# A feed-forward group's up product with the hidden units on the partitions

## The chip, the cores and the metric

The kernel runs on one core of a Trainium2 chip. The metric is the device time of one execution in microseconds; the median of three runs stands for a kernel. Engines are named as the profile names them: PE is TensorE (PEld its weight loads), DVE is VectorE, ACT is ScalarE, POOL is GpSimd, SP is SyncE, which here issues the DMAs.

## The reference, cut to what matters

There are 8 sequences of 64 image tokens and 128 text tokens, 1536 tokens of 256 numbers in all. The change touches only the last part, the feed-forward layer:

```python
def _absmean_core(W):
    gamma = jnp.mean(jnp.abs(W)) + EPS
    Ws = W / gamma
    return jnp.sign(Ws) * jnp.minimum(jnp.round(jnp.abs(Ws)), 1.0)   # -1, 0 or 1
...
def _L0_ffn_ref(x, W_fc, ln_w, ln_b, W_proj):
    h = jnp.einsum('btd,hd->bth', x, absmean(W_fc))      # 256 -> 1024
    h = jax.nn.gelu(h, approximate=False)
    h = layernorm(h, ln_w, ln_b)                         # over the 1024
    return jnp.einsum('bth,dh->btd', h, absmean(W_proj)) # 1024 -> 256
...
h = h + _L0_attn_ref(_layernorm(h), ...)
h = h + _L0_ffn_ref(_layernorm(h), ...)
```

## The kernel before

**Tiles.** The 1536 tokens are 12 tiles of 128, in three groups of four; `GROUP_ORDER` takes the two text groups first (s = 0 and 1 in the code, "first" and "second") and the image group last (s = 2). Pairs of tiles (`pair` 0 to 5) go through the second normalisation together. Every engine has its own program, written out by hand, and runs it strictly in that order; semaphores tie the engines together. `bank_uses()` says which of the eight PSUM banks holds what, in the order in which PE claims them, and `claim` makes PE wait until what a bank held before was read.

**Feed-forward part, per group.** `second_norm` takes each token's mean and variance on DVE. POOL subtracts the mean (`xn`) and raises the variance to the power -1/2 (`norm_rstd`). PE transposes `xn` (`transpose_x2`, four 128x128 pieces per pair); ACT copies the result rounded (`x2_hi`) and DVE the rest (`x2_lo`), since each product is taken on a high and a low part. `up` takes one tile of tokens as the stationary operand and streams 2 x 512 hidden units past it, eight matmuls of 512 columns, so that `g` has tokens on the partitions and 1024 hidden units along the row. ACT applies `gelu` with the scale `norm_rstd`, one number per partition. `g_statistics` takes mean and variance of each row of `g` on DVE (two BATCH_NORM_STATS2 of 512 and one aggregate). The down product sums over hidden units, so PE transposes `g` (`gT_pair(s, i)`: eight 128x128 transposes, four per chunk of 128 hidden units), ACT writes `gT_hi` with the scale `ln_w` (`g_hi`) and DVE `gT_lo` (`g_lo`). `down(s, i)` is 16 matmuls of 256 columns into one bank. The mean is not subtracted from `g`: `rows` holds what a mean of one adds to the output, `shift_h2` and `subtract_mean` on POOL bring it into `h` (for the last group `subtract_last_mean` on DVE does), and `finish` on DVE multiplies the down product by `g_rstd` and adds `h`. SP stores each tile as its `finish` ends.

**Order around the change.** PE (lines 708 to 740) interleaves: the up product of the second group with the transposes of the first, the up product of the image group with the transposes of the second and the down products of the first, then the transposes of the image group with the down products of the second, then the last four down products. DVE (lines 1273 to 1293) follows `STATISTICS_AFTER`, a table that says after which `g_lo` which `g_statistics` comes. ACT stands at lines 877 to 902, POOL at 1003 to 1015.

**Earlier in the program** PE makes 18 products `("qkv", m, c, group)` (m is V, then K, then Q). DVE takes the statistics of the three products of one m and c, POOL the power -1/2, DVE a slope and a shift (`qkv_affine`, `qkv_affine_end`), and ACT the three sigmoids. PE's product Q, 0, first goes into the bank that K, 0, first held, and so waits until ACT has read that one. `gram` is made later from the sigmoids of V; ACT scales it after the sigmoids of Q, 0, and PE's `mix_text` needs it.

Of the kernel before, what the change touches and what calls it, by code (L numbers as in the profile page):

```python
# [47 lines left out]
STATISTICS_AFTER = (((3,), (4,), (), (5,)), ((6, 7), (8,), (9,), (10,)), ((11,), (), (), ()))  # L48
# [6 lines left out]
def bank_uses():  # L55
# [90 lines left out]
    for i in range(GROUP_TILES):  # L146
        gT(second, i)
# [9 lines left out]
    for i in range(GROUP_TILES):  # L157
        use(("down", GROUP_TILES * image + i), (6, 7, 4, 5)[i])
# [3 lines left out]
def block(  # L162
# [6 lines left out]
    with ExitStack() as ctx:  # L169
# [41 lines left out]
        w_qkv_hi, _, _ = place("w_qkv_hi", [P, DIM_CHUNKS, 3 * DIM], fp32r)  # L211
        w_qkv_lo, _, _ = place("w_qkv_lo", [P, DIM_CHUNKS, 3 * DIM], fp32r)
        w_up, _, _ = place("w_up", [P, DIM_CHUNKS * HIDDEN])
        w_down, _, _ = place("w_down", [P, HIDDEN_CHUNKS * DIM])
        up_sign, _, _ = place("up_sign", [P, DIM_CHUNKS * HIDDEN], fp32r)
        down_sign, _, _ = place("down_sign", [P, HIDDEN_CHUNKS * DIM], fp32r)
        up_abs, _, _ = place("up_abs", [P, DIM_CHUNKS * HIDDEN], fp32, at_x2T)
        down_abs, _, _ = place("down_abs", [P, HIDDEN_CHUNKS * DIM], fp32, at_xn)
        squares, _, _ = place("squares", [P, P + HALF])
# [27 lines left out]
        g_var, _, _ = place("g_var", [P, TILES])  # L247
        g_rstd, _, _ = place("g_rstd", [P, TILES])
# [82 lines left out]
        g_var_ready, g_rstd_ready = sem("g_var_ready"), sem("g_rstd_ready")  # L331
        gT_hi_ready, gT_lo_ready = sem("gT_hi_ready"), sem("gT_lo_ready")
# [10 lines left out]
        def was_read(what):  # L343
# [30 lines left out]
            return final_ready, place_of(at[0]) + 1  # L374
# [11 lines left out]
        def _(sp):  # L386
# [33 lines left out]
            for n, t in enumerate(final_order):  # L420
# [6 lines left out]
        def _(pe):  # L427
# [168 lines left out]

            def gT(s, c):
# [3 lines left out]
            def down_pairs(s, i, c):  # L601
                w = down_sign[:, DIM * c:DIM * (c + 1)]
                at = slice(P * i, P * (i + 1))
                return [(gT_hi[s % 2][:, c, at], w), (gT_lo[s % 2][:, c, at], w)]

            def down(s, i):
# [3 lines left out]
                matmuls(bank[:, 0:DIM], [p for c in range(HIDDEN_CHUNKS) for p in down_pairs(s, i, c)])\  # L610
# [68 lines left out]
            matmuls(ffn_rows, [(row_weights[:, c, :], down_sign[:, DIM * c:DIM * (c + 1)])  # L679
# [49 lines left out]
            for i in range(GROUP_TILES):  # L729
                gT_pair(1, i)  # L730
# [13 lines left out]
        def _(act):  # L744
# [66 lines left out]

            def g_hi(s, i):
# [537 lines left out]
```

## Time and profile before

| | us |
|---|---|
| median of three runs | 127.13 (126.97 to 127.23) |
| the profiled execution, its own time | 127.07 |
| its span, first to last instruction | 125.3 |
| PE busy | 121.2 |
| DVE busy | 97.2 |
| ACT busy | 73.2 |
| POOL busy | 57.7 |

The span is 1.77 us shorter than that execution's own time; what lies around it is the start and the end of the program. Busy shares are means over the whole span; the timelines give the starts of single instructions, and from them comes the spacing of one piece of work to the next. The ends of matmuls in the trace are modelled, so the spacing of starts is used for PE.

### The profile page before, as it was taken

The page shows a single profiled execution, that of the slowest core. Times are in us where ns is not written, and L with a number is a line of the kernel's source. Part 1 is how long each engine was busy: PE and PEld are TensorE (multiplying, and loading weights), DVE is VectorE, ACT ScalarE, POOL GpSimd, SP SyncE. Part 2 cuts the span into 40 slices and gives each one's busy share as a digit, 9 for nine tenths or more (in the row PEclk, how much of TensorE's full clock was granted, in tenths as well). Part 3 has the DMA queues.
Part 4 walks back from the last instruction along what each step waited for, and adds up shares of the span by engine and source line. Part 5 has one row for each costly group of instructions (what it writes and reads, how often), then busy time and mean ns, then how long its engine had stood idle before and what let it go on. Part 6 is the DMA issues. An engine that isn't in the chain of part 4 may idle for free.

```text
span 125.3 us, 2541 instructions
## 1 busy us (share of the span) xinstructions
PE 121.2 (97%) x966; PEld 106.0 (85%) x966; DVE 97.2 (78%) x237; ACT 73.2 (58%) x115; POOL 57.7 (46%) x81
## 2 busy tenths in 40 slices
PE   7998999999999999999999999999999999999991
PEld 7976887888888797889987778888899899999990
DVE  0028698998969985769899999998899959995621
ACT  4001949999999367798247568886944647440000
POOL 1004303012110537179859999598939896300000
PEclk9999999999999999999999999999999999999999
DMA  4999993012000030000000000000001111012212
GB/s 124 297 391 399 409 415 137 5 40 46 0 0 3 5 83 6 0 0 5 0 0 0 0 0 8 0 3 0 5 0 42 42 42 31 16 55 71 84 50 81
DMA packets 4620, 9.06 MB, mean 72 GB/s; under 512 B 640, under 2 KB 2688, under 8 KB 4352
## 3 DMA queue, kind: packets, MB, share of 16 engines
q1 hardware_dynamic: 4608, 8.90, 20.3%
q8 instruction: 8, 0.13, 0.5%
q14 instruction: 4, 0.03, 0.1%
HBM read 6.80 MB, written 1.57 MB: 67 GB/s over the span
## 4 chain that ended last, share of the span: by engine, by line
PE 88%; DMA 7%; SPq 2%; DVE 0%; issue 0%; DVEq 0%
PE psum L436 20%; PE psum L496 18%; PE psum L442 11%; PE psum L585 9%; PE psum L594 9%; DMA embed<-embed_in 7%; PE psum L624 3%; PE psum L564 3%; PE psum L538 3%; PE psum L569 3%; PE psum L451 2%; PE psum L565 2%; PE psum L463 2%; PE psum L514 2%; SPq L388 1%; PE psum L523 1%
## 5 line engine op out<-in xcount | busy, mean ns | idle before, releaser
L436 PE MATMUL psum<-down_sign,gT_hi 128*128 128x256 f32 x96 | 23.6, 286 | 0.0
L436 PE MATMUL psum<-down_sign,gT_lo 128*128 128x256 f32 x96 | 23.3, 283 | 0.0
L814 ACT ACTIVATE gT_hi<-psum,columns 128x512 fp32r<-128x512 f32 x24 | 15.1, 688 | 7.8 <-PE psum L442 7.8
L436 PEld LDWEIGHTS psum<-down_sign,gT_lo 128*128 128x128 f32 x96 | 18.4, 191 | 0.1
L436 PEld LDWEIGHTS psum<-down_sign,gT_hi 128*128 128x128 f32 x96 | 18.3, 191 | 0.1
L1142 DVE SCALAR_TENSOR_TENSOR gT_lo<-psum,columns,gT_hi 128x512 fp32r<-128x512 f32 x24 | 16.9, 744 | 1.6 <-ACT gT_hi L814 1.5
L808 ACT ACTIVATE g<-psum,norm_rstd 128x1024 f32<-128x1024 f32 x12 | 13.4, 1115 | 6.1 <-PE psum L594 5.7
L1127 DVE BATCH_NORM_STATS2 g_stats<-g 128x6 f32<-128x512 f32 x24 | 15.2, 674 | 0.0
L772 ACT ACTIVATE act_qkv<-psum,bn_shift,bn_slope 128x512 f32<-128x512 f32 x18 | 12.7, 777 | 3.1 <-DVE bn_shift L1102 3.1
L1028 DVE BATCH_NORM_STATS2 norm_stats<-h 128x6 f32<-128x256 f32 x20 | 7.3, 413 | 9.0 <-DMA h<-text_in 8.9
L585 PE MATMUL psum<-up_sign,x2T_hi 128*128 128x512 f32 x48 | 13.9, 411 | 0.0
L1068 DVE BATCH_NORM_STATS2 bn_stats<-psum 128x6 f32<-128x512 f32 x18 | 12.1, 691 | 1.9 <-PE psum L496 1.9
L594 PE MATMUL psum<-up_sign,x2T_low 128*128 128x512 f32 x48 | 13.2, 396 | 0.0
L496 PE MATMUL psum<-xnT_hi,w_qkv_hi 128*128 128x512 f32 x32 | 13.1, 410 | 0.0
L442 PE MATMUL psum<-squares,g 128*128 128x128 f32 x96 | 12.6, 274 | 0.0
L496 PE MATMUL psum<-xnT_lo,w_qkv_hi 128*128 128x512 f32 x32 | 12.5, 392 | 0.0
L496 PE MATMUL psum<-xnT_hi,w_qkv_lo 128*128 128x512 f32 x32 | 12.5, 390 | 0.0
L936 POOL TENSOR_TENSOR bn_rstd<-bn_var,minus_half 128x1 f32<-128x1 f32 x6 | 4.0, 674 | 17.0 <-DVE bn_var L1078 17.0
L624 PE MATMUL psum<-embed 128*128 128x256 f32 x48 | 11.3, 385 | 0.5 <-DMA embed<-embed_in 0.5
L442 PEld LDWEIGHTS psum<-squares,g 128*128 128x128 f32 x96 | 10.7, 140 | 0.8 <-DVE x2T_low L1061 0.3
L624 PEld LDWEIGHTS psum<-embed 128*128 128x128 f32 x48 | 8.7, 190 | 2.4 <-DMA embed<-embed_in 1.3
L594 PEld LDWEIGHTS psum<-up_sign,x2T_low 128*128 128x128 f32 x48 | 8.9, 188 | 2.2 <-DVE x2T_low L1061 0.3
(110 smaller groups left out, 246.3 us busy)
## 6 DMA issues: line engine op xcount, KB each, us to landing
embed<-embed_in SPq DMA_DIRECT2D x6, 384.0 KB, 6.3
out<-h SPq DMA_DIRECT2D x12, 128.0 KB, 1.7
h<-text_in SPq DMA_DIRECT2D x2, 512.0 KB, 7.1
w_up<-w_up_in SPq DMA_DIRECT2D x1, 1024.0 KB, 9.6
w_down<-w_down_in SPq DMA_DIRECT2D x1, 1024.0 KB, 11.6
w_qkv<-w_qkv_in SPq DMA_DIRECT2D x1, 512.0 KB, 8.4
w_qkv<-w_qkv_in SPq DMA_DIRECT2D x1, 256.0 KB, 7.7
w_proj<-w_proj_in SPq DMA_DIRECT2D x1, 256.0 KB, 11.7
```

Source lines behind the costliest of these rows:

```text
L436: last = pe.matmul(dst, stationary, moving, start=(i == 0), stop=(i == len(pairs) - 1))
L442: last = pe.transpose(bank[:, P * i:P * (i + 1)], source, identity)
L496: last = pe.matmul(bank, stationary, moving, start=(i == 0), stop=(i == len(pairs) - 1))
L585: pe.matmul(bank, x2T_hi[:, k, at], w, start=(k == 0), stop=False)
L594: last = pe.matmul(bank, x2T_low[:, k, at], w, start=False, stop=(k == DIM_CHUNKS - 1))
L624: last = pe.matmul(psum[:, BANK[("embed", t)], 0:DIM], embed[:, f, P * t:P * (t + 1)], embed[:, f, GROUP:GROUP + DIM], start=(f == 0), sto ...
L772: act.activation(act_qkv[:, j, cols(group)], psum[:, BANK[what], :], ACT.Sigmoid, bias=bn_shift[:, j:j + 1], scale=bn_slope[:, j:j + 1])\
L808: act.activation(g[:, GROUP_TILES * (s % 2) + i, :], psum[:, bank:bank + 2, :], ACT.Gelu, scale=norm_rstd[:, 1, t:t + 1])\
L814: act.activation(gT_hi[s % 2][:, c, :], full(("gT", c, order[s])), ACT.Copy, scale=ln_w[:, c:c + 1])\
L1068: dve.bn_stats(bn_stats[:, j, 6 * group:6 * (group + 1)], full(("qkv", m, c, group)))\
L1127: dve.bn_stats(g_stats[:, t, half, :], g[:, GROUP_TILES * (s % 2) + i, 512 * half:512 * (half + 1)])\
L1142: dve.scalar_tensor_tensor(gT_lo[s % 2][:, c, :], psum[:, BANK[what], :], ln_w[:, c:c + 1], gT_hi[s % 2][:, c, :].bitcast(fp32), ALU.mult, ...
```

## The change

For the second text group alone the up product is turned round. The stationary operand is a block of 128 hidden units of `up_sign`, and the 512 tokens of the group stream past it: `up_by_hidden(j)` makes two chunks of 128 hidden units, again eight matmuls of 512 columns. `g` then has hidden units on the partitions, and the 32 transposes `gT_pair(1, i)` are gone. As a token's scale is no longer one number per partition, POOL multiplies it into `xn` for pairs 2 and 3 (and raises to the power first). A token's mean comes from two more columns of `down_sign`, 1/(1024 `ln_w`) as a high and a low part, so `down(1, i)` streams 258 columns. Its mean square comes from ACT (`square_by_hidden`), three additions of 1024 numbers and one of 512 on DVE, and four products with a column of ones on PE. `inverse_weights` makes the inverse of `ln_w` early on DVE. The last two groups' ends are interleaved (`FINISHED`).

```diff
+DOWN_WIDTH = DIM + 2
+FINISHED = ((0, 0), (0, 1), (0, 2), (0, 3), (1, 0), (1, 1), (2, 0), (2, 1), (1, 2), (1, 3), (2, 2), (2, 3))
...
+            def up_by_hidden(j):
+                what = ("up", GROUP_TILES * order[1] + j)
+                claim(what)
+                claim(("up2", what[1]))
+                pe.wait_ge(xT_hi_ready, DIM_CHUNKS * GROUPS + 4)
+                for i in range(2):
+                    for k in range(DIM_CHUNKS):
+                        w = up_sign[:, HIDDEN * k + P * (2 * j + i):HIDDEN * k + P * (2 * j + i + 1)]
+                        pe.matmul(psum[:, BANK[what] + i, :], w, x2T_hi[:, k, cols(order[1])], start=(k == 0), stop=False)
+                pe.wait_ge(xT_lo_ready, DIM_CHUNKS * GROUPS + 4)
...
+            def squares_by_token():
+                bank = psum[:, BANK[("down", GROUP_TILES * order[1])], SQUARE_COLUMNS]
+                pe.wait_ge(square_sum_ready, CHUNKS_APART)
+                for i in range(GROUP_TILES):
+                    last = pe.matmul(bank[:, i:i + 1], square_sum[:, P * i:P * (i + 1)], ones[:, 0:1], start=True, stop=True)
...
             def down_pairs(s, i, c):
-                w = down_sign[:, DIM * c:DIM * (c + 1)]
+                w = down_sign[:, c, 0:DOWN_WIDTH if s == 1 else DIM]
...
-            up_tile(1, 0)
             transpose_x2(3)
+            up_by_hidden(0)
             for i in range(GROUP_TILES):
                 gT_pair(0, i)
                 if i + 1 < GROUP_TILES:
-                    up_tile(1, i + 1)
+                    up_by_hidden(i + 1)
...
             for i in range(GROUP_TILES):
-                gT_pair(1, i)
...
                 down(1, i)
+                if i == 1:
+                    squares_by_token()
...
+                if pair in (2, 3):
+                    pool.wait_ge(norm_rstd_ready, GROUPS + pair + 1)
+                    for t in range(first_tile(pair), first_tile(pair) + 2):
+                        pool.tensor_scalar(xn[:, t, :], h[:, t, :], norm_moments[:, 1, t, 0:1],
+                                           norm_rstd[:, 1, t:t + 1], ALU.subtract, ALU.mult).then_inc(xn2_ready[pair], 1)
...
+            g_rsqrt(2, range(4), 1)
+            g_rsqrt(1, range(0, 2), 2)
+            subtract_mean(1, range(0, 2), 3, 2)
+            g_rsqrt(1, range(2, 4), 3)
+            subtract_mean(1, range(2, 4), 4, 3)
...
+            inverse_weights()
             for group in order:
                 qkv_statistics(K, 0, group)
```

In the lists below a row is one instruction (or several like it) in the order of the program: line, operation, output and inputs, shape, and the semaphores waited for. `squares` holds the identity of the transposes, `w_parts` is a scratch tile of `inverse_weights`.

PE from the `rows` product to the first transposes of `g`, before:

```order
L436 MATMUL psum<-row_parts_hi,ones 128x512 [waits row_parts_lo_ready,row_parts_hi_ready,xT_lo_ready]
L436 MATMUL psum<-row_parts_lo,ones 128x512
L585 MATMUL psum<-up_sign,x2T_hi 128x512 [waits xT_hi_ready,g_ready]
L585 MATMUL psum<-up_sign,x2T_hi 128x512 x3
L594 MATMUL psum<-up_sign,x2T_low 128x512 [waits xT_lo_ready]
L594 MATMUL psum<-up_sign,x2T_low 128x512 x3
L463 MATMUL psum<-squares,xn 128x128 [waits xn2_ready_p3,xT_lo_ready]
L463 MATMUL psum<-squares,xn 128x128 [waits xn2_ready_p3]
L463 MATMUL psum<-squares,xn 128x128 x2
L442 MATMUL psum<-squares,g 128x128 [waits h2_ready,g_ready]
```

The same place after the change:

```order
L456 MATMUL psum<-row_parts_hi,ones 128x512 [waits row_parts_lo_ready,row_parts_hi_ready,xT_lo_ready]
L456 MATMUL psum<-row_parts_lo,ones 128x512
L483 MATMUL psum<-squares,xn 128x128 [waits xn2_ready_p3,xT_lo_ready]
L483 MATMUL psum<-squares,xn 128x128 [waits xn2_ready_p3]
L483 MATMUL psum<-squares,xn 128x128 x2
L626 MATMUL psum<-x2T_hi,up_sign 128x512 [waits xT_hi_ready,g_ready]
L626 MATMUL psum<-x2T_hi,up_sign 128x512 x3
L631 MATMUL psum<-x2T_low,up_sign 128x512 [waits xT_lo_ready]
L631 MATMUL psum<-x2T_low,up_sign 128x512 x3
L462 MATMUL psum<-squares,g 128x128 [waits h2_ready,g_ready]
```

The transposes of pair 3 stand ahead of the second group's first product, which now waits for all four tiles of the group and not for pair 2 alone.

DVE, from the third `g_statistics` of the first group on, before:

```order
L1127 BN_STATS g_stats<-g 128x6 [waits g_ready]
L1127 BN_STATS g_stats<-g 128x6
L1130 BN_AGGR g_moments<-g_stats 128x2 [waits g_stat]
L1061 TENSOR_TENSOR x2T_low<-psum,x2T_hi 128x2x256 [waits xT_hi_ready]
L1142 SCALAR_TENSOR_TENSOR gT_lo_60<-psum,columns,gT_hi_59 128x512 [waits gT_hi_ready] x2
```

And after the change, from the second `g_statistics` on:

```order
L1217 BN_STATS g_stats<-g 128x6 [waits g_ready]
L1217 BN_STATS g_stats<-g 128x6
L1220 BN_AGGR g_moments<-g_stats 128x2 [waits g_stat]
L1150 TENSOR_TENSOR x2T_low<-psum,x2T_hi 128x2x256 [waits xT_hi_ready]
L1217 BN_STATS g_stats<-g 128x6 [waits g_ready]
L1217 BN_STATS g_stats<-g 128x6
L1220 BN_AGGR g_moments<-g_stats 128x2 [waits g_stat]
L1302 SCALAR_TENSOR_TENSOR gT_lo_60<-psum,columns,gT_hi_59 128x512 [waits gT_hi_ready] x2
```

`x2T_low` of pair 3 moved ahead of the third `g_statistics`; the first two still stand ahead of it.

DVE from the last `finish` of the first group to the sum that `squares_by_token` waits for, after:

```order
L1313 SCALAR_TENSOR_TENSOR h<-psum,g_rstd,h 128x256 [waits bank_full7,h2_complete]
L1302 SCALAR_TENSOR_TENSOR gT_lo_60<-psum,columns,gT_hi_59 128x512 [waits gT_hi_ready] x2
L1257 TENSOR_TENSOR square_sum<-square_sum,g_square 128x1024 [waits square_sum_ready,g_square_ready]
L1217 BN_STATS g_stats<-g 128x6 [waits g_ready]
L1217 BN_STATS g_stats<-g 128x6
L1220 BN_AGGR g_moments<-g_stats 128x2 [waits g_stat]
L1225 SCALAR_TENSOR_TENSOR g_var<-g_moments,norm_eps 128x4 [waits g_moment]
L1302 SCALAR_TENSOR_TENSOR gT_lo_60<-psum,columns,gT_hi_59 128x512 [waits gT_hi_ready] x2
L1257 TENSOR_TENSOR square_sum<-square_sum,g_square 128x1024 [waits square_sum_ready,g_square_ready]
L1262 TENSOR_TENSOR square_sum<-square_sum 128x512 [waits square_sum_ready]
```

Two pairs of `g_lo` and one `g_statistics` of the image group stand between the additions, and all of it is ahead of `square_sum`'s last instruction.

## Rows read from the trace of the kernel before

**Rows 1.** Page, part 1: busy us (share of span) and instruction count by engine.

```profile
PE 121.2 (97%) x966; PEld 106.0 (85%) x966; DVE 97.2 (78%) x237; ACT 73.2 (58%) x115; POOL 57.7 (46%) x81
```

**Rows 2.** Page, part 4: shares of the span in the chain that ended last.

```profile
PE 88%; DMA 7%; SPq 2%; DVE 0%; issue 0%; DVEq 0%
```

**Rows 3.** PE timeline (start us, us, engine, line, operation, tile, count), 91-93 us.

```profile
91.56 1.04 PE L442 MATMUL psum<-squares,g 128*128 128x128 f32 x8
92.35 1.17 PE L585 MATMUL psum<-up_sign,x2T_hi 128*128 128x512 f32 x4
```

**Rows 4.** Waits of PE's weight loads: us in total, times, longest us.

```profile
PEld psum L442 <- DVE gT_lo L1142: 0.2, 1, 0.2
```

**Rows 5.** All engines' timeline, 67 to 77 us; bracketed: idle before, releaser.

```profile
67.66 0.68 DVE L1061 TENSOR_TENSOR x2T_low<-psum,x2T_hi 128x512 fp32r<-128x512 f32 x1
...
68.40 1.20 PE L594 MATMUL psum<-up_sign,x2T_low 128*128 128x512 f32 x4
68.87 1.83 POOL L928 TENSOR_SCALAR xn<-h,norm_moments 128x256 f32<-128x256 f32 x2
...
69.43 0.60 PE L463 MATMUL psum<-squares,xn 128*128 128x128 f32 x4
...
72.47 1.20 PE L585 MATMUL psum<-up_sign,x2T_hi 128*128 128x512 f32 x4
...
74.87 1.04 PE L442 MATMUL psum<-squares,g 128*128 128x128 f32 x8
...
75.53 1.23 DVE L1127 BATCH_NORM_STATS2 g_stats<-g 128x6 f32<-128x512 f32 x2
...
76.92 0.64 DVE L1061 TENSOR_TENSOR x2T_low<-psum,x2T_hi 128x512 fp32r<-128x512 f32 x1
```

**Rows 6.** Timeline of DVE, 33 to 36 us.

```profile
33.73 0.15 DVE L1099 SCALAR_TENSOR_TENSOR bn_minus_slope<-bn_rstd,columns 128x1 f32<-128x1 f32 x1
33.92 0.22 DVE L1102 SCALAR_TENSOR_TENSOR bn_shift<-bn_moments,bn_minus_slope,bn_offset 128x1 f32<-128x1 f32 x1
...
35.33 0.70 DVE L1068 BATCH_NORM_STATS2 bn_stats<-psum 128x6 f32<-128x512 f32 x1 [0.52 <-PE psum L496]
```

**Rows 7.** Timeline of ACT, 34 to 48 us.

```profile
34.40 2.12 ACT L772 ACTIVATE act_qkv<-psum,bn_shift,bn_slope 128x512 f32<-128x512 f32 x3
...
47.06 2.18 ACT L790 ACTIVATE gram<-psum,squares 128x128 f32<-128x128 f32 x8
```

**Rows 8.** Timeline of PE, 35 to 50 us.

```profile
35.92 0.48 PE L496 MATMUL psum<-xnT_hi,w_qkv_hi 128*128 128x512 f32 x1
...
49.41 1.57 PE L538 MATMUL psum<-act_qkv,gram 64*64 64x128 f32 x64
```

**Rows 9.** Groups by line and shape: busy us, mean ns, idle before.

```profile
L1090 DVE SCALAR_TENSOR_TENSOR down_sign<-down_abs,thresholds,down_sign 128x1024 fp32r<-128x1024 f32 x2 | 2.6, 1280 | 0.0
...
L655 PE MATMUL psum<-abs_sums,ones 128*128 128x2 f32 x2 | 0.3, 210 | 0.0
```

**Rows 10.** Timeline of PE, 103 to 110 us.

```profile
103.59 1.91 PE L442 MATMUL psum<-squares,g 128*128 128x128 f32 x16
...
107.24 1.04 PE L442 MATMUL psum<-squares,g 128*128 128x128 f32 x8
...
110.02 1.04 PE L442 MATMUL psum<-squares,g 128*128 128x128 f32 x8
```

**Rows 11.** Timeline of ACT, 104 us.

```profile
104.22 2.42 ACT L814 ACTIVATE gT_hi<-psum,columns 128x512 fp32r<-128x512 f32 x4 [1.51 <-PE psum L442]
```

**Rows 12.** Timeline of DVE, 105 to 109 us.

```profile
105.28 1.40 DVE L1142 SCALAR_TENSOR_TENSOR gT_lo<-psum,columns,gT_hi 128x512 fp32r<-128x512 f32 x2
106.60 1.28 DVE L1127 BATCH_NORM_STATS2 g_stats<-g 128x6 f32<-128x512 f32 x2
...
108.24 1.41 DVE L1142 SCALAR_TENSOR_TENSOR gT_lo<-psum,columns,gT_hi 128x512 fp32r<-128x512 f32 x2
```

**Rows 13.** Page, part 2: granted clock of PE in 40 slices, 9 is full.

```profile
PEclk9999999999999999999999999999999999999999
```

More of the change, by code:

```diff
@@ L146, in bank_uses @@
     for i in range(GROUP_TILES):
-        gT(second, i)
         if i + 1 < GROUP_TILES:
@@ L157, in bank_uses @@
     for i in range(GROUP_TILES):
-        use(("down", GROUP_TILES * image + i), (6, 7, 4, 5)[i])
+        use(("down", GROUP_TILES * image + i), (4, 5, 0, 1)[i])
     return uses
@@ L418, in _ @@
             swap_halves(w_proj_lo)
-            for n, t in enumerate(final_order):
+            for n, (s, i) in enumerate(FINISHED):
+                t = GROUP_TILES * order[s] + i
                 sp.wait_ge(final_ready, n + 1)
@@ L595, in up @@
                     last.then_inc(bank_full[BANK[("up", t)] + half], 1)
+            def up_by_hidden(j):
[8 more added lines that the diff above has]
+                pe.wait_ge(xT_lo_ready, DIM_CHUNKS * GROUPS + 4)
+                for i in range(2):
+                    for k in range(DIM_CHUNKS):
+                        w = up_sign[:, HIDDEN * k + P * (2 * j + i):HIDDEN * k + P * (2 * j + i + 1)]
+                        last = pe.matmul(psum[:, BANK[what] + i, :], w, x2T_low[:, k, cols(order[1])], start=False,
+                                         stop=(k == DIM_CHUNKS - 1))
+                    last.then_inc(bank_full[BANK[what] + i], 1)
+            def squares_by_token():
[3 more added lines that the diff above has]
+                    last = pe.matmul(bank[:, i:i + 1], square_sum[:, P * i:P * (i + 1)], ones[:, 0:1], start=True, stop=True)
+                last.then_inc(token_squares_full, 1)
             def gT(s, c):
@@ L609, in down @@
                 pe.wait_ge(gT_lo_ready, HIDDEN_CHUNKS * (s + 1))
-                matmuls(bank[:, 0:DIM], [p for c in range(HIDDEN_CHUNKS) for p in down_pairs(s, i, c)])\
+                if s == 1:
+                    pe.wait_ge(w_inverse_ready, 3)
+                matmuls(bank[:, 0:DOWN_WIDTH if s == 1 else DIM], [p for c in range(HIDDEN_CHUNKS) for p in down_pairs(s, i, c)])\
                     .then_inc(bank_full[BANK[what]], 1)
@@ L810, in gelu, with gelu_by_hidden, square_by_hidden, hi_by_hidden @@
                     .then_inc(g_ready, 1)
+            def gelu_by_hidden(j):
+                what = ("up", GROUP_TILES * order[1] + j)
+                full(what)
+                full(("up2", what[1]))
+                act.activation(g[:, GROUP_TILES + j, :], psum[:, BANK[what]:BANK[what] + 2, :], ACT.Gelu).then_inc(g_ready, 1)
+            def square_by_hidden(j):
+                act.wait_ge(g_ready, GROUP_TILES + j + 1)
+                if j == 3:
+                    act.wait_ge(square_sum_ready, 1)
+                to = square_sum[:, :] if j == 0 else g_square[:, (j - 1) % 2, :]
+                act.activation(to, g[:, GROUP_TILES + j, :], ACT.Square).then_inc(g_square_ready, 1)
+            def hi_by_hidden(j):
+                act.wait_ge(g_ready, GROUP_TILES + j + 1)
+                act.wait_ge(w_apart_ready, 1)
+                for i in range(2):
+                    c = 2 * j + i
+                    act.activation(gT_hi[1][:, c, :], g[:, GROUP_TILES + j, GROUP * i:GROUP * (i + 1)], ACT.Copy,
+                                   scale=w_apart[:, c:c + 1]).then_inc(gT_hi_ready, 1)
             def g_hi(s, i):
                 for c in (2 * i, 2 * i + 1):
-                    act.activation(gT_hi[s % 2][:, c, :], full(("gT", c, order[s])), ACT.Copy, scale=ln_w[:, c:c + 1])\
+                    act.activation(gT_hi[s][:, c, :], full(("gT", c, order[s])), ACT.Copy, scale=ln_w[:, c:c + 1])\
                         .then_inc(gT_hi_ready, 1)
@@ L1138, in g_lo, with lo_by_hidden @@
+            def lo_by_hidden(j):
+                for i in range(2):
+                    c = 2 * j + i
+                    dve.wait_ge(gT_hi_ready, HIDDEN_CHUNKS + c + 1)
+                    dve.scalar_tensor_tensor(gT_lo[1][:, c, :], g[:, GROUP_TILES + j, GROUP * i:GROUP * (i + 1)],
+                                             w_apart[:, c:c + 1], gT_hi[1][:, c, :].bitcast(fp32), ALU.mult, ALU.subtract)\
+                        .then_inc(gT_lo_ready, 1)
             def g_lo(s, i):
```

222 lines of the change are left out of this document (164 added, 58 removed).

## The prediction

> **What bounds the kernel now.** I read the page's busy shares first [rows 1]: PE is busy for 121.2 of 125.3 us, the next engine, DVE, for 97.2. The chain that ended last gives PE 88% of the span and DVE nothing [rows 2]. So almost every microsecond taken from PE's program shortens the run, and every microsecond for which PE has to wait lengthens it. A busy share cannot tell where a new wait would arise, so after it I read the timelines and walked the changed order through them, engine by engine. All of it is summed against the profiled execution's 127.07 us, which is 0.06 under the median of 127.13.
>
> **What is removed.** Eight transposes of `g` take 0.79 us on PE, from 91.56 to 92.35 [rows 3]. Four such pieces go: 4 x 0.79 = **-3.16**. PE runs back to back there, so all of it is on the path. One wait of PE for `gT_lo`, 0.2 us [rows 4], came from DVE being held by statistics of the second group, which are gone as well: **-0.2** (0 if something else holds DVE there).
>
> The up product keeps its count and its shape, 4 x 8 matmuls of 512 columns, so I cost it at nothing. The other half of the trade is on ACT, DVE and POOL, and in what PE waits for.
>
> **First new wait: pair 3 ahead of the second group's product.** Before, PE goes from the `rows` product straight to the up product of tile 0 at 72.47, for which pair 2 is enough, then transposes pair 3, and reaches the first transposes of `g` at 74.87 [rows 5]. After, the transposes of pair 3 come at 72.47, and the first `up_by_hidden` needs both parts of all four tiles. The high part is ready before the low one, which stands on DVE behind two `g_statistics`. These two start where they did, since nothing ahead of them on DVE changed, and the third would have started at 75.53; in its place now comes `x2_lo(3)`, 0.64 us, to 76.17 [rows 5]. PE follows a `x2T_low` by 0.06: one ended at 67.66 + 0.68 = 68.34 and PE went on at 68.40. The four low matmuls and what follows then took until 69.43, 1.03 us [rows 5]. So PE is through at 75.53 + 0.64 + 0.06 + 1.03 = 77.26 instead of 74.87: **+2.39** (2.28 if the four take 0.92, as back to back). Behind this wait on PE stands everything else in its queue; nothing else is ready to fill it.
>
> POOL now raises to the power ahead of the two `xn` pieces of pair 3, and its `tensor_scalar` has a second operation. Pair 3's two pieces ended at 68.87 + 1.83 = 70.70 [rows 5]; one power later is under 1 us, so about 71.6, ahead of PE's 72.47. Were the second operation to make the pieces dearer by some tenths, the wait for DVE until 76.2 would cover it. I cost it at nothing.
>
> **Second new wait: eight small instructions early on DVE.** `inverse_weights` stands ahead of the K statistics, each instruction waiting for the one before it. Two dependent small ones start 0.19 apart, 33.73 to 33.92 [rows 6]; eight make about 1.4 us (1.2 if only their own 0.15 counted, 2.0 at 0.27 apart). The slope and shift of K, 0 ended at 33.92 + 0.22 = 34.14 and now at 35.55. ACT, which began these sigmoids at 34.40 [rows 7], begins them at about 35.58; the first of three takes a third of 2.12 us and some latency, 0.78, so it ends at 36.36. PE's product Q, 0 began at 35.92 [rows 8] and now waits for that bank until 36.42: +0.50. DVE had 0.52 us of idle time at 35.33 [rows 6], so later statistics, the sigmoids of Q and with them `gram` come not 1.4 but some 0.8 late; `gram` ended at 47.06 + 2.18 = 49.24 and PE's mix began at 49.41 [rows 7, 8], already waiting for it. Short waits of PE on DVE soon after that, by my estimate some 0.25 in all, fall away. I take **+0.55** (0.3 to 1.1, by the spacing of the eight).
>
> **What is added on PE.** Four products of one column in full precision: the trace has one such product, of two columns, in two passes that are busy for 0.3 us together [rows 9], and eight transposes, which load as many weights as these eight passes do, in 0.79 [rows 3]. I take **+0.79**, the row with the same loads; ends 0.4 and 4 x 0.3 = 1.2. Two more columns in 64 matmuls: a matmul of 512 columns and one of 256 differ by about 0.11 us in the starts, so two columns are about 0.001 us: **+0.07** (0 to 0.11).
>
> **Third new wait: the sum of squares.** `squares_by_token` is in PE's queue right behind `down(1, 1)` and waits for the last of DVE's additions. Count both from the end of `down(0, 3)`, where before the 16 transposes began, at 103.59. PE: gT, gT, down, gT, down, until 110.02, so 6.43 us [rows 10]. ACT started its first `gT_hi` there at 104.22, 0.63 in; four take 2.42, so one is ready some 0.69 later [rows 11], and DVE begins `g_lo(2, 0)` at 1.32. Its chain from there: two `g_lo`, 1.32 (105.28 to 106.60), an addition, `g_statistics` with the variance, 1.64 (106.60 to 108.24), two `g_lo` again, 1.32 [rows 12], an addition, and the halves. An addition of 1024 numbers isn't in the trace: a three-operand instruction of 1024 takes 1.28 with its latency, 1.20 apart [rows 9], one of 512 takes 0.64 [rows 5]; I take 1.20, as the count of numbers is the same, with 0.64 as the low end. The halves take some 0.7. Sum: 1.32 + 1.32 + 1.20 + 1.64 + 1.32 + 1.20 + 0.7 = 8.70, plus 0.06 to PE: 8.76. PE is there at 6.43: **+2.33** (1.2 with the cheap additions, 2.5 with the dear ones). That `g_lo` and statistics of the image group stand between the additions is what makes it late: PE waits at the head of its queue, with `gT_pair(2, 3)` and six down products behind it.
>
> The Trainium skill, page "VectorE: DVE Perf Modes", section "The perf-mode tier table", holds `tensor_tensor` on fp32 at its slowest mode, 2293 ns for 2048 elements; halved that is an estimate of about 1.15 us for 1024, which would leave the wait at about +2.2. It speaks against the cheap additions, and the trace's 0.64 for 512 agrees with it.
>
> Added on ACT (copies from SBUF in place of copies from PSUM, four squares) is work beside PE: ACT is busy for 73.2 us only [rows 1]. The tail, with half of the second group's `subtract_mean` on POOL behind `down(1, 3)`, ends by my walk about 1 us ahead of the last down product. If that cover is gone, POOL sets the end.
>
> **The sum:** -3.16 - 0.2 + 2.39 + 0.55 + 0.79 + 0.07 + 2.33 = +2.77. So 127.07 + 2.77 = 129.84; I say **129.8 us**, slower by 2.1%. All low ends together: -3.16 - 0.2 + 2.28 + 0.3 + 0.4 + 0 + 1.2 = +0.8, 127.9; all high ends: -3.16 + 2.39 + 1.1 + 1.2 + 0.11 + 2.5 = +4.1, 131.2.
>
> **Rivals.** *The squares don't hold PE.* If DVE's chain is no longer than 6.43 - 1.32 = 5.1 us, the third wait is gone and the time is 127.07 + 2.77 - 2.33 = 127.5. Against it: the two `g_lo` pairs and the statistics alone make 4.28 [rows 12], which leaves 0.8 for three additions. For it: the trace shows no such addition.
>
> *Not slower: DVE's new instructions are cheap.* If small dependent ones follow each other at about 0.1 and the additions cost about 0.3, both the early wait and the wait for the squares vanish; the point is the same 5.1 us and, early, about 0.86 us for the eight, which the slack at 34.14 to 34.40 and at 35.33 takes up. Then -3.16 - 0.2 + 2.39 + 0.79 + 0.07 = -0.11: 126.96, no change that can be told. Against it: the rows above, 0.19 apart and 0.64 for 512.
>
> *The clock falls.* PE's granted clock is full in every slice [rows 13], its higher level of 2.4 GHz, with PE busy all the time. At 1.2 GHz a down product of 1.9 us would take 3.8. Two of them after the long wait would make 129.84 + 3.8 = 133.6. The Trainium skill, page "TensorE: Matmul & The Clock Gate", section "Why this matters for your kernels", warns of idle gaps between bursts of matmuls, which put the clock back to half; no run here shows such a gap.
>
> **How the numbers follow.** The forecast 0.78; squares without a wait 0.08; cheap DVE 0.10; clock 0.04. A difference of under 0.2% can't be told from none on this kernel. Slower: the forecast, 0.05 of the first rival and the clock, 0.87. Within 0.2%: 0.03 of the first rival, whose 127.5 lies close to the bound, and half of cheap DVE, 0.08. Faster: the other half, 0.05. The range runs from 127.4, just below the first rival, to 131.2, and leaves out cheap DVE and the clock.
>
> **What would show it.** Right: no transposes of `g` for the second group; PE idle before the first `up_by_hidden`'s low part with `x2T_low` as releaser, 1 to 1.5 us, and about 0.8 us more ahead of its high part; PE idle for some 2.3 us before the products with ones, released by DVE's `square_sum`; Q, 0 on PE about 0.5 late. Wrong: an addition of 1024 far under 1.2 us, `inverse_weights` under 0.9 us in all, an end set by POOL's row terms, or slower matmuls of 258 columns.

## The result, and the profile after

The changed kernel takes **132.56 us** (131.52 to 133.18, median of four runs), the kernel before, run beside it, 127.05 us (126.86 to 127.23): a ratio of 1.043, interval 1.036 to 1.050. It is slower, as forecast, but by 5.5 us and not by 2.8, and it lies above the range (127.4 to 131.2). The profiled execution took 132.37 us.

The page of the changed kernel, parts 1 and 4 (busy us by engine; shares of the chain that ended last), and part 2's row of PE's granted clock in 40 slices:

```profile
PE 122.9 (94%) x942; PEld 107.6 (82%) x942; DVE 100.6 (77%) x245; ACT 76.7 (59%) x119; POOL 61.0 (47%) x83
...
PEclk9999999999999999999999999999999999558999
...
PE 77%; DVE 18%; issue 2%; ACT 1%; POOL 0%; ACTq 0%; DVEq 0%; POOLq 0%
```

Against [rows 1]: PE has 24 instructions fewer and is nevertheless busy for 1.7 us more. Against [rows 2]: DVE, which had nothing of the chain, has 18% of it. And against [rows 13]: three of the 40 slices no longer stand at 9. That row is the surprise, so it comes first, in stretches.

Stretches of the changed kernel, core 0: length, then busy us (and instructions) of PE, PEld, DVE, ACT and POOL; the number behind POOL's is the granted clock:

```profile
102.00:112.00 10.00, 7.64 (x65) 7.43 (x63) 9.86 (x18) 4.63 (x7) 1.04 (x1) 0.98 0.09 28
112.00:117.00 5.00, 5.00 (x24) 5.00 (x25) 3.52 (x10) 1.37 (x2) 2.85 (x5) 0.50 0.00 0
117.00:122.00 5.00, 5.00 (x39) 5.00 (x38) 3.41 (x10) 0.00 (x0) 2.37 (x4) 0.86 0.00 0
```

From 112 to 117 us the clock is 0.50: 1.2 GHz, the lower of the two levels. PE is busy for all 5 us there, but with 24 matmuls. In finer stretches the clock reads 1.00 until 111.4 us and 0.50 from 111.6 to 118.2, about 6.8 us in all, so it falls just after PE takes up work again. The mean clock of the whole execution says the same: (1 - 0.974) x 130.6 / 0.5 = 6.8 us. Three of the kernel's four executions have 0.974; the fourth has 0.987, which makes 3.4 us by the same sum. What PE did before the fall is in its timeline (the rows that answer to [rows 10]; L456 is the down product):

```profile
102.25 1.91 PE L462 MATMUL psum<-squares,g 128*128 128x128 f32 x16
...
105.92 1.04 PE L462 MATMUL psum<-squares,g 128*128 128x128 f32 x8
...
111.24 1.61 PE L640 MATMUL psum<-ones,square_sum 128*128 128x1 f32 x8 [2.36 <-DVE square_sum L1262]
112.71 1.95 PE L462 MATMUL psum<-squares,g 128*128 128x128 f32 x8
114.31 0.56 PE L456 MATMUL psum<-down_sign,gT_hi 128*128 128x258 f32 x1
114.67 0.42 PE L456 MATMUL psum<-down_sign,gT_lo 128*128 128x258 f32 x1
114.89 0.42 PE L456 MATMUL psum<-down_sign,gT_hi 128*128 128x258 f32 x1
```

PE stands idle for 2.36 us, released by DVE's `square_sum`: the third new wait, where the prediction put it. Behind it everything runs at about half pace. Eight transposes take 1.60 us (112.71 to 114.31) where they took 0.79 [rows 3]; products of 258 columns start 0.22 apart, and 0.12 apart only from 118.33 on. In the stretch ahead of the wait the same 258-column products start 0.12 apart too, so the two columns cost nothing.

What PE waited for is this part of DVE's program in the changed kernel (two residues, an addition, a `g_statistics`, two residues, an addition, the halves):

```profile
103.84 1.40 DVE L1302 SCALAR_TENSOR_TENSOR gT_lo<-psum,columns,gT_hi 128x512 fp32r<-128x512 f32 x2
105.15 1.22 DVE L1257 TENSOR_TENSOR square_sum<-square_sum,g_square 128x1024 f32<-128x1024 f32 x1
106.29 1.28 DVE L1217 BATCH_NORM_STATS2 g_stats<-g 128x6 f32<-128x512 f32 x2
...
107.92 1.40 DVE L1302 SCALAR_TENSOR_TENSOR gT_lo<-psum,columns,gT_hi 128x512 fp32r<-128x512 f32 x2
109.24 1.22 DVE L1257 TENSOR_TENSOR square_sum<-square_sum,g_square 128x1024 f32<-128x1024 f32 x1
110.49 0.69 DVE L1262 TENSOR_TENSOR square_sum<-square_sum 128x512 f32<-128x512 f32 x1
```

The start of the program shifts from run to run (the product of `abs_sums` on PE starts at 32.17 us in the profile before, at 31.68 in this one), so I count from that product. The ends, on DVE, of the kernel before and then of the changed one:

```profile
122.67 0.48 DVE L1150 SCALAR_TENSOR_TENSOR h<-psum,g_rstd,h 128x256 f32<-128x256 f32 x1 [1.43 <-PE psum L436]
```
```profile
125.87 0.88 DVE L1313 SCALAR_TENSOR_TENSOR h<-psum,g_rstd,h 128x256 f32<-128x256 f32 x2 [0.86 <-POOL h L1060]
127.94 0.48 DVE L1313 SCALAR_TENSOR_TENSOR h<-psum,g_rstd,h 128x256 f32<-128x256 f32 x1 [1.19 <-PE psum L456]
```

The last `finish` starts 5.76 us later than before (127.94 - 31.68 = 96.26 for 122.67 - 32.17 = 90.50). It divides so, by the starts on PE:

| step of the prediction | forecast | measured | where it is read |
|---|---|---|---|
| `gT` pieces and the `gT_lo` wait gone | -3.36 | -3.85 | first `gT` of the first group to first `gT` of the third: 24.87 for 28.72 |
| early wait (`inverse_weights`) | +0.55 | +0.72 | first up product, 63.44 for 63.21, and 0.49 of start |
| between that and what follows the `rows` products | 0 | +0.20 | 9.46 for 9.26 |
| wait for x2 of pair 3 | +2.39 | +2.08 | from what follows the `rows` products to the first `gT`: 4.48 for 2.40 |
| wait for the sum of squares | +2.33 | +2.56 | the 16 transposes to the squares, 8.99; before, to the next piece, 6.43 |
| squares on PE, two columns | +0.86 | +1.47 | 111.24 to 112.71 |
| transposes and down products behind them | 0 | +2.58 | 0.81 and 1.77, at the lower clock |
| sum | +2.77 | +5.76 | |

The first wait, in the timelines of PE, DVE and POOL of the changed kernel (answers to [rows 5]):

```profile
72.90 0.79 PE L483 MATMUL psum<-squares,xn 128*128 128x128 f32 x4
74.47 1.17 PE L626 MATMUL psum<-x2T_hi,up_sign 128*128 128x512 f32 x4 [0.78 <-ACT x2T_hi L814]
76.34 1.20 PE L631 MATMUL psum<-x2T_low,up_sign 128*128 128x512 f32 x4 [0.71 <-DVE x2T_low L1150]
```
```profile
74.25 1.23 DVE L1217 BATCH_NORM_STATS2 g_stats<-g 128x6 f32<-128x512 f32 x2
...
75.65 0.64 DVE L1150 TENSOR_TENSOR x2T_low<-psum,x2T_hi 128x512 fp32r<-128x512 f32 x1
```
```profile
70.66 2.43 POOL L1016 TENSOR_SCALAR xn<-h,norm_moments,norm_rstd 128x256 f32<-128x256 f32 x2
```

Two holes with the two releasers that the prediction names, the second behind DVE's second `g_statistics`. PE was through at 77.38; the walk had said 77.26. These are readings of two executions whose starts differ: from what follows the `rows` products it took 4.48 us, where the walk has 4.79 (72.47 to 77.26). POOL was not ready ahead of PE: its two pieces for pair 3 ended at 73.09, and PE began their transposes at 72.90.

### The profile page after: what moved, and what is told of

Its sections match the earlier page's. It is cut to its first block, busy times and chain, and to the rows that moved or that the text cites. A ratio compares the mean times of both kernels' runs of the same rounds, so it can differ in the third digit from the quotient of the medians.

```text
span 130.6 us, 2520 instructions
## 1 busy us (share of the span) xinstructions
PE 122.9 (94%) x942; PEld 107.6 (82%) x942; DVE 100.6 (77%) x245; ACT 76.7 (59%) x119; POOL 61.0 (47%) x83
## 4 chain that ended last, share of the span: by engine, by line
PE 77%; DVE 18%; issue 2%; ACT 1%; POOL 0%; ACTq 0%; DVEq 0%; POOLq 0%
PE psum L516 17%; PE psum L456 11%; PE psum L672 9%; PE psum L462 6%; DVE g_stats L1217 6%; DVE gT_lo L1294 4%; PE psum L614 4%; PE psum L605 4%; PE psum L631 3%; PE psum L665 3%; PE psum L584 3%; PE psum L558 2%; PE psum L589 2%; PE psum L585 2%; PE psum L626 2%; PE psum L471 2%
## 5 line engine op out<-in xcount | busy, mean ns | idle before, releaser
L456 PE MATMUL psum<-down_sign,gT_hi 128*128 128x256 f32 (+1 forms) x96 | 25.2, 299 | 0.0
L456 PE MATMUL psum<-down_sign,gT_lo 128*128 128x256 f32 (+1 forms) x96 | 24.8, 295 | 0.0
L456 PEld LDWEIGHTS psum<-down_sign,gT_hi 128*128 128x128 f32 x96 | 19.6, 204 | 0.1
L456 PEld LDWEIGHTS psum<-down_sign,gT_lo 128*128 128x128 f32 x96 | 19.5, 204 | 0.1
L886 ACT ACTIVATE gT_hi<-psum,columns 128x512 fp32r<-128x512 f32 x16 | 10.2, 690 | 8.6 <-PE psum L462 8.6
L1302 DVE SCALAR_TENSOR_TENSOR gT_lo<-psum,columns,gT_hi 128x512 fp32r<-128x512 f32 x16 | 11.3, 745 | 3.6 <-ACT gT_hi L886 3.5
L1028 POOL TENSOR_TENSOR h<-h,proj_bias 128x256 f32<-128x256 f32 x12 | 8.4, 734 | 4.2 <-DVE down_sign L1180 4.2
L1217 DVE BATCH_NORM_STATS2 g_stats<-g 128x6 f32<-128x512 f32 x16 | 10.2, 677 | 0.0
L857 ACT ACTIVATE g<-psum,norm_rstd 128x1024 f32<-128x1024 f32 x8 | 8.9, 1118 | 1.0 <-PE psum L614 1.0
L1042 POOL TENSOR_TENSOR h<-h,rows 128x256 f32<-128x256 f32 x12 | 9.4, 814 | 0.0
L462 PE MATMUL psum<-squares,g 128*128 128x128 f32 x64 | 9.0, 292 | 0.0
L605 PE MATMUL psum<-up_sign,x2T_hi 128*128 128x512 f32 x32 | 8.9, 400 | 0.0
```

What stands on the lines that cost most here:

```text
L456: last = pe.matmul(dst, stationary, moving, start=(i == 0), stop=(i == len(pairs) - 1))
L462: last = pe.transpose(bank[:, P * i:P * (i + 1)], source, identity)
L605: pe.matmul(bank, x2T_hi[:, k, at], w, start=(k == 0), stop=False)
L857: act.activation(g[:, GROUP_TILES * (s % 2) + i, :], psum[:, bank:bank + 2, :], ACT.Gelu, scale=norm_rstd[:, 1, t:t + 1])\
L886: act.activation(gT_hi[s][:, c, :], full(("gT", c, order[s])), ACT.Copy, scale=ln_w[:, c:c + 1])\
L1042: pool.tensor_tensor(h[:, t, :], h[:, t, :], rows[:, 1, :], ALU.add).then_inc(h2_shifted, 1)
```

## The experiments

Theory A: PE's standing still let the clock fall, and the fall is the 3 us that the forecast lacks. Theory B: the one-column passes, or the work behind them, are that slow by themselves.

**1. Keep PE busy through the wait.**

```diff
                 bank = psum[:, BANK[("down", GROUP_TILES * order[1])], SQUARE_COLUMNS]
+                spare = claim(("down", GROUP_TILES * order[1] + 2))
+                for _ in range(20):
+                    pe.matmul(spare[:, 0:DIM], gT_hi[1][:, 0, 0:P], down_sign[:, 0, 0:DIM], start=True, stop=True)
                 pe.wait_ge(square_sum_ready, CHUNKS_APART)
```

> The changed kernel with 20 throwaway 256-column products on TensorE just ahead of the wait for the sum of squares (into the bank that the third down product of the group overwrites). 20 x 0.12 us = 2.4 us, as long as TensorE stood still there (2.36 us), so the wait itself stays as long and only the idling goes. Theory A (the idling let the granted clock fall): the eight passes of the squares product take about 0.8 us instead of 1.47, the eight transposes behind them 0.8 instead of 1.60, the 258-column products stand 0.12 us apart from the first on, and the time falls by 3.2 us, to about 129.3 us. Theory B (the one-column passes and the work behind them are that slow by themselves, or lower the clock by themselves): 1.47 us and 1.60 us stay, and the time stays at 132.4 us or is longer.

Measured: **129.87 us** (129.31 to 130.20), 1.022 of before (1.018 to 1.027). PE's timeline and one stretch of this kernel:

```profile
111.83 1.05 PE L643 MATMUL psum<-ones,square_sum 128*128 128x1 f32 x8
112.75 1.07 PE L462 MATMUL psum<-squares,g 128*128 128x128 f32 x8
113.58 0.36 PE L456 MATMUL psum<-down_sign,gT_hi 128*128 128x258 f32 x1
```
```profile
112.00:117.00 5.00, 5.00 (x44) 5.00 (x45) 4.53 (x13) 1.27 (x2) 2.75 (x5) 1.00 0.00 0
```

The same instructions, no more idling, a clock of 1.00 (0.998 to 1.000 over its four executions): 44 matmuls in the 5 us that held 24. The eight passes take 0.92 us (112.75 less 111.83) and not 1.47, the transposes 0.83. Counted from the `abs_sums` product, the last `finish` comes 3.13 us sooner than in the changed kernel (125.41 - 32.28 = 93.13 for 127.94 - 31.68 = 96.26); theory A had 3.2. Theory B falls. Twenty products for nothing make this kernel 2.7 us faster, and it stands within 0.1 us of the forecast's 129.84. That closeness is luck in part: without the slow clock the table above comes to 5.76 - 3.13 = 2.63 us, as the misses of the other terms nearly cancel.

**2. The same pause in the kernel before**, with nothing of the change:

```diff
             g_rsqrt(2)
+            what = ("down", GROUP_TILES * order[1] + 1)
+            pool.wait_ge(bank_full[BANK[what]], nth[what])
+            for n in range(3):
+                pool.tensor_tensor(spare[:, :], rows[:, 0, :], rows[:, 1, :], ALU.add).then_inc(pause_over, 1)
+                pool.wait_ge(pause_over, n + 1)
...
                 down(1, i)
+                if i == 1:
+                    pe.wait_ge(pause_over, 3)
```

> The kernel before, with a pause on TensorE and nothing else: behind the second down product of the second group it waits for three additions of 128x256 on GpSimd, which is done by then (3 x about 0.8 us with their semaphores, 2.4 us). No squares product, no wider down product. Theory A: the clock falls here too; behind the pause the eight transposes take 1.6 us instead of 0.8 and some 18 products stand 0.21 us apart instead of 0.12: 2.4 + 0.8 + 1.7 = 4.9 us more than before, 132.0 us. Theory B: the pause alone, 129.5 us.

Measured: **130.81 us** (130.25 to 131.80), 1.031 of before (1.026 to 1.036). Stretch and timeline of PE:

```profile
112.00:117.00 5.00, 3.80 (x20) 3.80 (x21) 1.80 (x3) 1.37 (x2) 1.07 (x2) 0.66 0.08 26
```
```profile
113.20 1.97 PE L444 MATMUL psum<-squares,g 128*128 128x128 f32 x8 [2.46 <-POOL spare L1023]
114.82 0.56 PE L438 MATMUL psum<-down_sign,gT_hi 128*128 128x256 f32 x1
115.18 0.41 PE L438 MATMUL psum<-down_sign,gT_lo 128*128 128x256 f32 x1
...
116.61 0.28 PE L438 MATMUL psum<-down_sign,gT_hi 128*128 128x256 f32 x1
116.72 0.28 PE L438 MATMUL psum<-down_sign,gT_lo 128*128 128x256 f32 x1
```

The clock falls here too, behind a pause of 2.46 us, without any of the change's instructions: 1.62 us for the eight transposes, products 0.21 apart. So a pause can be enough, though it was not in every execution: the mean granted clock is 0.987 in three of the four and 1.000 in the fourth (130.25 us). In the profiled one the clock was low for 3.4 us (113.1 to 116.5) against 6.8 in the changed kernel, so there are some eight slow products and not eighteen: theory A's mechanism holds, its 132.0 was too much. Why the lower clock lasts twice as long in one trace these runs don't tell. The changed kernel's fourth execution, at 0.987, fits 3.4 us as well, so the length is not fixed by the kernel alone.

**3. Take the wait away by order alone.** The sum hangs on one engine's queue, DVE's:

```diff
             finish(0, 2)
-            g_statistics(2, 2)
             finish(0, 3)
             g_lo(2, 0)
             add_to_square_sum(2)
-            g_statistics(2, 3)
             g_lo(2, 1)
...
             g_lo(2, 3)
-            subtract_last_mean()
-            moments_of_columns(1)
+            g_statistics(2, 2)
+            g_statistics(2, 3)
+            moments_of_columns(1)
+            subtract_last_mean()
```

On POOL `g_rsqrt(2)` goes behind the first half of the second group's.

> The changed kernel with another order on VectorE (and, to match, on GpSimd): the statistics of the last group's third and fourth tile (1.45 us each, with their mean) are made behind the residue of that group's last chunk instead of between the additions of squares; the second half's moments come ahead of the subtraction of the last group's mean. The sum of squares should be ready 2 x 1.45 = 2.9 us sooner, at about 108.1 us, and TensorE, which comes to it at 108.7, should not wait. Theory A: the wait (2.36) and the clock (3.2) go, 5.6 us together: 126.9 us. Theory B: only the wait goes: 130.2 us. A third theory (VectorE has as much to do as before, and its late work becomes the end): the last additions wait for VectorE or GpSimd instead of TensorE, 128 us or more.

Measured: **128.43 us** (128.06 to 129.63), 1.012 of before (1.008 to 1.016). PE and DVE:

```profile
109.73 1.05 PE L640 MATMUL psum<-ones,square_sum 128*128 128x1 f32 x8 [0.51 <-DVE square_sum L1262]
```
```profile
122.97 1.27 DVE L1313 SCALAR_TENSOR_TENSOR h<-psum,g_rstd,h 128x256 f32<-128x256 f32 x3 [1.37 <-POOL h L1060]
```

The wait is down to 0.51 us and the clock stays at 1.00 in the profile; of the six executions one shows 0.986 (129.63 us). The statistics between the additions were most of what made the sum late. Of the 5.6 us 4.1 came. What is missing is the third theory in part: PE's last matmul starts at 122.92, but three `finish` queue behind POOL's last row term and end at 124.24. (Below, "kernel 3" is this one.)

**4. The x2 wait: one line on DVE.** In kernel 3, `x2_lo(3)` moved ahead of `g_statistics(0, 1)`:

> The kernel with the sum of squares first, and the residue of the second group's second pair of x2 taken on VectorE ahead of the statistics of the first group's second tile instead of behind them (1.4 us). The prediction's first wait names two parts, ScalarE's x2 and then the queue on VectorE. If the queue on VectorE is what holds the second half of the first transposed up product (0.71 us of idle TensorE there), that idle time goes, and 0.7 us of the time: 127.7 us. ScalarE's part (0.78 us) stays. If the late statistics then hold the first group's gelu data or its scale instead, 128.4 us.

Measured: **127.34 us** (126.94 to 128.00, 12 runs), 1.003 of before (1.001 to 1.005), 1.1 us less than kernel 3. PE:

```profile
72.89 0.79 PE L483 MATMUL psum<-squares,xn 128*128 128x128 f32 x4
74.45 1.17 PE L626 MATMUL psum<-x2T_hi,up_sign 128*128 128x512 f32 x4 [0.78 <-ACT x2T_hi L814]
75.46 1.08 PE L631 MATMUL psum<-x2T_low,up_sign 128*128 128x512 f32 x4
```

The second hole is gone, the first is as it was. From the transposes to the first `gT` it is 3.48 us (72.89 to 76.37) for 4.48, so DVE's queue was 1.0 of the 2.08. That is more than the 0.71 that the idle time showed, since the modelled end of a matmul hides part of a hole: by the starts, the four high products take 1.01 us instead of 1.87 and the four low ones 0.91 instead of 1.04.

**5. The early wait: `inverse_weights` into DVE's idle time**, in kernel 3:

```diff
-            inverse_weights()
             for group in order:
                 qkv_statistics(K, 0, group)
...
             g_statistics(0, 2)
+            inverse_weights()
             g_lo(0, 0)
```

> The kernel with the sum of squares first, and the eight small operations of the inverse weights moved on VectorE: out of the place ahead of K's first statistics, into the idle time behind the statistics of the first group's third tile (1.55 us idle there). The prediction's second wait says that they cost 0.55 us where they stood (0.3 to 1.1); the traces give about 0.7. If that is right: 0.5 to 0.7 us less than the kernel with the sum first (128.4), 127.8 us, with TensorE's mix and first up product that much sooner. If the delay was made up further on anyway, 128.4 us.

Measured: **129.87 us** (129.77 to 130.13), 1.4 us more than kernel 3. Early on PE gained as expected (Q, 0 started 0.68 sooner, from the `abs_sums` product), then lost 2.0 us ahead of the first group's third piece of transposes (85.19 us for 84.03, where it had been 0.82 ahead). PE, then DVE, and POOL beside it:

```profile
85.19 1.31 PE L462 MATMUL psum<-squares,g 128*128 128x128 f32 x8 [1.64 <-DVE gT_lo L1302]
```

```profile
77.33 0.17 DVE L1232 TENSOR_SCALAR w_parts<-w_parts 128x8 f32<-128x8 f32 x1
77.54 2.92 DVE L1235 SCALAR_TENSOR_TENSOR w_apart<-columns,w_parts 128x8 f32<-128x8 f32 x1
80.50 0.20 DVE L1238 RECIPROCAL w_parts<-w_apart 128x8 f32<-128x8 f32 x1
```
```profile
77.62 2.82 POOL L1042 TENSOR_TENSOR h<-h,rows 128x256 f32<-128x256 f32 x4
```

One instruction on 128x8 numbers took 2.92 us; in its old place it took 0.17. It has two operands in SBUF, and it ended as POOL's four additions ended (77.62 + 2.82 = 80.44). DVE was idle there, yet the instruction had to wait; experiment 6 asks whether it was for POOL. PE's idle 1.64 us did not bring the clock down: it is 1.00 in all six executions.

**6. Does POOL hold DVE?** In kernel 3, POOL's `shift_h2(2)` waits until all residues of the second group are done (`pool.wait_ge(gT_lo_ready, 2 * HIDDEN_CHUNKS)`).

> The kernel with the sum of squares first, and GpSimd's four additions of the last group's shift made to start only when all eight residues of the second group are done. Those residues are read from SBUF; a pair took 1.87 to 2.12 us while GpSimd worked, and 1.41 us where it stood idle. If the two slow each other, the third pair of residues takes 1.4 us instead of 2.12, the four additions 2.8 instead of 3.74 unless they meet other SBUF reads of VectorE, and the additions of squares (1.22) that they now meet get longer. If the residues are slow for another reason, the third pair stays at 2.1 us. The time itself should stay within 0.5 us of 128.4.

Measured: 128.54 us (two runs), as kernel 3. The third pair in kernel 3, the same pair here, and POOL here:

```profile
95.71 2.12 DVE L1294 SCALAR_TENSOR_TENSOR gT_lo<-g,w_apart,gT_hi 128x512 fp32r<-128x512 f32 x2
```
```profile
95.90 1.41 DVE L1295 SCALAR_TENSOR_TENSOR gT_lo<-g,w_apart,gT_hi 128x512 fp32r<-128x512 f32 x2
```
```profile
100.50 3.72 POOL L1042 TENSOR_TENSOR h<-h,rows 128x256 f32<-128x256 f32 x4 [5.58 <-DVE gT_lo L1295]
```

The third pair of residues takes 1.41 us and not 2.12; the first two, still beside POOL's row terms, take 1.90 and 1.96. POOL's four additions met an addition of squares that DVE had begun at 100.34, so they still take 3.72 where they took 2.8 undisturbed. DVE's addition, which came first, kept its 1.22 us, although it had been expected to get longer. So each can hold the other. In experiment 5 DVE's record starts 0.08 us ahead of POOL's and the instruction still waited for all four additions, so there the starts don't tell who came first. The Trainium skill, page "SBUF — State Buffer", section "Who interferes with whom", has a rule for this: a VectorE instruction with two inputs in SBUF and a GpSimd instruction that reads SBUF share a way in, and the later one waits out the earlier. On the sharing these two runs agree (2.92 us for 0.17, 2.12 for 1.41); on who waits, the addition begun at 100.34 us does, as POOL came second there.

**7. All moves together**, with the last tile's mean of the second group taken from POOL to DVE (`subtract_last_mean` makes it with one instruction more) and the second addition of squares ahead of `g_lo(2, 0)`:

> The kernel with the sum of squares first, with both moves (inverse weights later, residue of x2 sooner), the second addition of squares ahead of the third group's first residue (VectorE stood idle for 1.0 us there), and the last tile's mean of the second group taken off GpSimd (1.67 us) and made by one operation of VectorE (0.42 us). Expected from the kernel with the sum first: 0.7 for each of the moves, 0.5 for what was left of the wait for the sum, 0.6 to 0.8 for the three additions that stood at the end behind GpSimd: 2.5 us, 125.9 us, 0.8% faster than the kernel before. If TensorE is held elsewhere by VectorE, 126.9 us or more.

Measured: **128.85 us** (128.48 to 129.45 in five runs; a sixth, with a granted clock of 0.987, took 131.18), 1.015 of before (1.012 to 1.019), so the case of 126.9 us or more came. It has `inverse_weights` in the place of experiment 5, and the same instruction took 2.76 us there; PE waited for `gT_lo` twice, 0.72 and 1.64 us.

**8. The same with `inverse_weights` left where the change put it:**

> The kernel with the sum first and the residue of x2 sooner (127.3 us), with the second addition of squares ahead of the third group's first residue, and the last tile's mean of the second group on VectorE; the inverse weights stay where the change put them. In the kernel with the residue sooner TensorE still waited 0.51 us for the sum, and three additions stood behind GpSimd at the end, about 0.8 us. Both gone: 126.0 us, 0.7% faster than the kernel before. If the end is set by VectorE's own row of work, not by GpSimd: 126.8 us.

Measured: **126.47 us** (126.25 to 126.94, 12 runs), 0.996 of before (0.994 to 0.998). The wait for the sum is 0.16 us, and the last `finish` is released by PE:

```profile
121.83 0.48 DVE L1315 SCALAR_TENSOR_TENSOR h<-psum,g_rstd,h 128x256 f32<-128x256 f32 x1 [0.48 <-PE psum L456]
```

0.9 us came of the 1.3 expected.

**9. The same with the inverse weights made by POOL**, where it was idle early (twelve small instructions and a power, 19.9 to 25.3 us; the threshold `TINY` goes from 2^-100 to 2^-50, as its square is now used):

```diff
+            inverse_weights()
             bn_rsqrt(0)
             bn_rsqrt(1)
...
+                pool.tensor_tensor(w_apart[:, :], ln_w, w_parts[:, 0, :], ALU.add).then_inc(w_part_ready, 1)
...
+                pool.tensor_tensor(w_parts[:, 1, :], w_parts[:, 0, :], minus_one[:, :], ALU.pow).then_inc(w_part_ready, 1)
```

> The same, with the inverse weights made on GpSimd, between its second and third scale of the norms and its first of the query, key and value products, where it stood idle for 7.3 us (some 12 operations of 0.2 us and one power, about 4 us). VectorE is rid of the eight small operations (1.54 us). If these are what the prediction's second wait says, the eight value transposes behind K's first product take 0.8 us instead of 1.36 and the time falls by 0.5 to 0.7 us, to about 125.4 us. If GpSimd's operations hold VectorE's operations with two inputs in SBUF, or the delay was made up further on, 126.0 us or more.

Measured: **126.08 us** (125.59 to 126.68), 0.993 of before (0.990 to 0.995): the best of all, 1.0 us under the kernel before and 6.5 under the changed one. PE:

```profile
35.18 1.04 PE L463 MATMUL psum<-squares,act_qkv 128*128 128x128 f32 x8
35.98 0.48 PE L517 MATMUL psum<-xnT_hi,w_qkv_hi 128*128 128x512 f32 x1
```

Q, 0 starts 0.80 us behind the transposes' start, as before, where the changed kernel has 1.45 (34.68 to 36.13). That is the early wait, gone. Of its 0.7 us 0.4 show in the medians of experiments 8 and 9, whose single times overlap; counted from the `abs_sums` product, the profiled end comes 0.61 sooner (121.52 - 32.19 = 89.33 for 121.83 - 31.89 = 89.94). The time is not the 125.4 hoped for but on the side of "126.0 us or more"; where the rest went is not shown.

## Why the prediction was right or wrong

**The step that failed** is the third rival, "the clock falls", set at 0.04, and with it the sum: it let PE stand still for 2.33 us and priced the work behind at the rows of a PE that never stands still. What the fall costs was a term put at nothing; it measured 3.13 us. The prediction argued from a clock that is full in every slice [rows 13], "with PE busy all the time". That is a statement about the kernel before, and the forecast itself had just taken its condition away. Experiment 1 shows the price, and experiment 2 that a pause alone can suffice. The page "TensorE: Matmul & The Clock Gate" of the Trainium skill, section "Why this matters for your kernels", which the prediction weighed and left at 0.04, warns of idle gaps between bursts of matmuls. The runs here agree on the effect, at gaps shorter than the page names: one of 2.36 us lowered the clock in all four executions of the changed kernel, and one of 2.46 us in three of four (experiment 2). Where the longest gap late in the profile was 1.64 us (experiments 5 and 7), it stayed at 1.00 in 11 of 12 executions, and where it was 0.51 us behind the second group's down products (experiments 3, 4 and 6), at 0.994 or more in 19 of 20. The rival's own size, two down products at half pace, 3.8 us, was nearer than the forecast's nothing: 0.55 on the squares, 0.81 on the transposes and 1.77 on the down products make 3.13. The forecast's range left the clock out.

**Wait for the sum of squares.** Right in place, releaser and size: 2.56 for 2.33. An addition of 1024 takes 1.22 us (1.20 taken); DVE began its first residue 1.59 us behind PE's transposes and not 1.32, since it still had a `finish` in front. That the statistics between the additions make it late is shown by experiment 3; with one addition moved ahead of a `g_lo` as well, experiment 8 has 0.16 us of wait left.

**Wait for x2.** Right in both holes and releasers; 2.08 for 2.39. One half was DVE's queue (1.0, experiment 4). The other half stays with ACT as releaser (0.78 us of idle PE in experiment 4); no run takes it away.

**Early wait.** 0.72 for 0.55, with the chain of eight at 1.54 us for the 1.4 taken. At Q, 0 it is 0.65 (1.45 for 0.80); the 0.25 that was to fall away soon after did not. Experiment 9 takes the wait at Q, 0 away.

**POOL ahead of the transposes, at nothing.** With the second operation two pieces of `xn` cost 2.43 us for 1.83, and pair 3's end at 73.09 where the walk had 71.6. For pair 3 the wait for DVE covers this, as the prediction allowed. For pair 2, which it did not weigh, PE's weight loads wait 0.33 us for POOL's `xn`, and the table's +0.20 lies there: a small miss of a term put at nothing.

**Removal.** 3.85 for 3.36. The four pieces cost 3.52 where they stood (87.18 to 102.25 is 15.07 us, before 18.59), 0.88 each, since the work behind a piece also starts with a delay: four up matmuls take 1.01 us behind transposes (87.72 to 88.73, before) and 0.91 behind other matmuls (89.09 to 90.00, changed). 0.33 more went in the stretch of the first group's transposes; there the third piece took 1.03 us before (81.27 to 82.30) and 0.80 after, which is the wait for `gT_lo` that was forecast at 0.2.

**Squares on PE.** 0.92 at the full clock for 0.79; two columns nothing for 0.07, so slower matmuls of 258 columns, named as what would make it wrong, did not come.

**The tail.** The last `finish` was released by PE, as forecast, but two before it waited 0.86 us for POOL; once PE was faster (experiment 3), POOL set the end.

**Copies from SBUF at nothing.** Beside POOL three pairs of residues took 1.87, 1.95 and 2.12 us for 1.41 (1.7 us together); this was not in the working. DVE then began the last group's first residue 0.27 us later than walked, so at most that much of it reached the sum.

## What to carry to other kernels

When a sum ends with a new wait on an engine that never waited, price the work behind the wait at the lower clock as well, as a term and not as a rival. A chain of small work that another engine needs should be walked through its queue for what stands in between; here the order of a dozen lines on DVE was worth more than the instructions that the change saved. Idle time of DVE was free here only for instructions that did not read two operands from SBUF beside POOL.

## What the hardware showed that was not expected

- A pause of 2.36 us on PE brought the granted clock to its lower level of 1.2 GHz (0.50 in the stretch from 112 to 117 us) for 6.8 us, and one of 2.46 us in the kernel before for 3.4 us. Executions of one kernel differ: a mean clock of 0.974 three times and 0.987 once, and 0.987 three times and 1.000 once.
- A DVE instruction on 128x8 numbers, with two operands in SBUF, took 2.92 us beside four additions of POOL, 0.17 without them. POOL's four additions took 3.7 us beside such DVE work, 2.8 without it.
